# Moving the second lane's rotation to ScalarE and GpSimd in the opening of an attention and MLP kernel

**Trace summary.** How to read it: one execution, slowest core, us unless ns; L and a number is a source line. 1 busy time by engine, 2 the same in 40 slices (tenths; PEclk the granted TensorE clock), 3 DMA queues, 4 the chain that set the end, 5 groups by cost and what they waited for, 6 DMA issues and landing times.

```text
span 317.9 us, 7156 instructions; the slowest of 8 cores (315.0 to 317.9 us)
## 1 busy us (share of the span) xinstructions
PE 278.1 (87%) x2486; PEld 173.7 (55%) x2494; DVE 231.0 (73%) x854; ACT 224.8 (71%) x448; POOL 186.9 (59%) x209
## 2 busy tenths in 40 slices
PE   8899889989869789977989989989989999899784
PEld 3455344333514335665656657657657667567573
DVE  6699997888766546797776776766866857966454
ACT  7333277667628887686789699699698798786741
POOL 6527143853343899849869659659659658740010
PEclk9997599999989999999999999999999999999999
DMA  7336565455102000011101111101101101211101
GB/s 165 118 106 153 159 143 155 130 145 159 53 3 99 4 0 19 18 36 41 28 16 34 36 27 38 30 12 39 38 4 41 36 4 41 50 31 29 41 3 33
DMA packets 15315, 18.38 MB, mean 58 GB/s; under 512 B 5013, under 2 KB 10915, under 8 KB 15279
## 3 DMA queue, kind: packets, MB, share of 16 engines
q1 hardware_dynamic: 14863, 17.73, 21.3%
q10 hardware_dynamic: 416, 0.20, 0.2%
HBM read 10.97 MB, written 2.10 MB: 41 GB/s over the span
## 4 chain that ended last, share of the span: by engine, by line
PE 38%; ACT 23%; DVE 17%; issue 11%; POOL 5%; DMA 4%; SPq 1%; another core or an unknown queue 1%; ACTq 0%; POOLq 0%; DVEq 0%
ACT PX L1310 5%; PE ps L479 5%; PE ps L647 5%; DVE ps L953 5%; PE ps L589 4%; PE ps L764 3%; PE ps L544 3%; DVE PX L1017 3%; PE ps L698 3%; PE ps L662 3%; PE ps L561 3%; ACT L1206 2%; PE ps L682 2%; ACT RAW L1300 2%; PE ps L541 2%
## 5 line engine op out<-in xcount | busy, mean ns | idle before, releaser
L953 DVE CUSTOM_DVE_ANT_0 ps<-ps,causal 128x512 f32<-128x512 f32 (+3 forms) x128 | 59.5, 519 | 10.3 <-PE ps L544 9.1
L1536 POOL TENSOR_TENSOR inv<-ss,nhalf 128x16 f32<-128x16 f32 x16 | 46.9, 2929 | 1.3
L1552 POOL TENSOR_TENSOR RS<-RAW,rot 128x512 f32<-128x512 f32 x32 | 41.1, 1290 | 1.8 <-ACT RAW L1300 1.7
L1310 ACT ACTIVATE PX<-PX,nm 128x128 f32<-128x128 f32 x128 | 39.1, 392 | 0.0
L544 PE MATMUL ps<-KA,QA 96*128 96x512 bf16 (+1 forms) x112 | 31.4, 337 | 5.2 <-DVE nmax L953 4.4
L561 PE MATMUL ps<-QA,KA 128*128 128x384 bf16 (+3 forms) x120 | 30.3, 305 | 4.2 <-ACT PT L1264 2.1
L1264 ACT ACTIVATE opened<-ps 128x512 f32<-128x512 f32 (+1 forms) x48 | 23.3, 533 | 13.3 <-PE ps L561 11.1
L1017 DVE CUSTOM_DVE_ANT_0 PX<-ps,band 128x128 f32<-128x128 f32 x128 | 28.2, 285 | 5.6 <-PE ps L682 5.5
L1264 ACT ACTIVATE PT<-ps 128x512 f32<-128x512 f32 (+1 forms) x48 | 23.1, 532 | 12.1 <-PE ps L561 7.3
L647 PE MATMUL ps<-wqkv,ZT 128*128 128x512 f32 x64 | 30.8, 603 | 0.9 <-ACT ZT L1275 0.9
L1300 ACT COPY RAW<-ps 128x1024 f32<-128x1024 f32 x16 | 16.2, 1012 | 16.9 <-PE ps L647 16.9
(11 more groups left out here) (157 smaller groups left out, 699.5 us busy)
## 6 DMA issues: line engine op xcount, KB each, us to landing
V_even<-V_odd SPq DMA_DIRECT2D x32, 130.0 KB, 2.3
QA<-parts SPq DMA_DIRECT2D x24, 96.0 KB
KA<-parts SPq DMA_DIRECT2D x24, 96.0 KB
wqkv<-in_wqkv SPq DMA_DIRECT2D x2, 768.0 KB, 5.2
parts<-opened SPq DMA_DIRECT2D x2, 384.0 KB, 2.8
parts<-opened SPq DMA_DIRECT2D x6, 128.0 KB
w<-in_w SPq DMA_DIRECT2D x1, 682.0 KB
RS<-in_head_rope SPq DMA_DIRECT2D x1, 512.0 KB, 4.3
```

The lines of the kernel that those rows point to most:

```text
L953: ins = v.tensor_tensor_reduce(for_max(x)[:, c0:c0 + w], for_max(x)[:, c0:c0 + w], causal[:, S - w:S], -1.0, -NEG, ALU.add, ALU.min, nmax[ ...
L1310: ins = a.activation(PX[:, h * P:(h + 1) * P], PX[:, h * P:(h + 1) * P], ACT.Exp, bias=nm[:, h:h + 1], scale=-1.0)
L1536: g.tensor_tensor(inv[m % 2][:, :], ss[:, :], nhalf[:, :], ALU.pow).then_inc(inv_ready, 1)
L1552: ins = g.tensor_tensor(turned[:, w, :, :, :], by_half[:, w, :, :, :], table[:, w, :, :].unsqueeze(1).to_broadcast([P, H2, 2, E2 // 2]), A ...
```

**Timings so far.**

- time, median of 3 runs: 321.13 us (320.7 to 321.35)
- profiled execution: its own time: 319.67 us
- its span on the slowest core: 317.9 us (315.0 to 317.9 over the cores)
- PE busy: 278.1 us (87%)
- DVE busy: 231.0 us (73%)
- ACT busy: 224.8 us (71%)
- POOL busy: 186.9 us (59%)
- chain of waits, shares of the span: PE 38%, ACT 23%, DVE 17%, issue 11%, POOL 5%, DMA 4%
- TensorE's granted clock, 20 to 30 us, 30 to 40 us, 40 to 60 us: 0.87, 0.50, 0.97

**Reference program.**

```python
# x: (16, 512, 128)
x = x + attn(_layernorm(x))       # 16 heads of width 8, causal, rotary by pairs, softmax, @ wo.T
x = x + ffn(_layernorm(x))        # two layers of local attention (8 heads of 64, window 64) and a gated MLP

def attn(x, wq, wk, wv, wo):
    q, k, v = split_heads(x @ wq.T), split_heads(x @ wk.T), split_heads(x @ wv.T)
    q = q * cos + rotate_half(q) * sin
    k = k * cos + rotate_half(k) * sin
    scores = einsum('bhqd,bhkd->bhqk', q, k) / sqrt(hd)
    pattern = softmax(where(causal_mask, min, scores))
    return einsum('bhqk,bhkd->bhqd', pattern, v) merged @ wo.T
```

**Patch.**

`normalise(0)` moves ahead of `open_moments(1)`, and each half of `head_rotate` goes behind its `open_low`. VectorE no longer has the second lane's products by cos and sin: ScalarE copies its projections from PSUM to `RAW` (`second_over`), and GpSimd does the products and sums from there (`second_sums`). GpSimd's `second_parts` and ScalarE's `open_middle(1, w)` come at step 15, behind the first unit's maxima. TensorE projects the second lane's k behind step 2 and its values behind step 5. The rows of unit 0's maxima are issued on ScalarE's queue instead of SyncE's.

```diff
--- before.py
+++ after.py
@@ -374,7 +374,8 @@
                     lay_out(u + 2)
                 u = unit_at(x, TURN_MAX)
                 if u is not None:
-                    lay_maxima(u)
+                    if u:
+                        lay_maxima(u)
                     if u == 0:
                         for w in range(2):
                             store(1, w)
@@ -531,7 +532,7 @@
                     pe.wait_ge(v1_ready[0], 1)
                 if x == UNIT_STEPS:
                     for w in range(2):
-                        pe.wait_ge(roped[LANES - 1][w], 2)
+                        pe.wait_ge(roped[LANES - 1][w], 1)
                 pe.wait_ge(*past(maxed, x - 2 if x < ALONE else x - 1))
                 dst, base = for_max(x), SEG[CHUNKS[c][0]][0]
                 for r in CHUNKS[c]:
@@ -815,14 +816,15 @@
             warm_up(WARM_BETWEEN)
             for w in range(2):
                 open_project(0, w)
+            head_project()
             open_turn(1)
-            head_project()
             open_values(0)
-            for w in range(2):
-                open_project(1, w)
+            open_project(1, 0)
             for x in range(ALONE):
                 attention_step(x)
                 if x == 2:
+                    open_project(1, 1)
+                if x == 5:
                     open_values(1)
             for s in range(FIRST_SLOT, LAST_SLOT):
                 before, now, after, third = (ITEM_AT.get(s + n) for n in (-1, 0, 1, 3))
@@ -916,14 +918,10 @@
 
 
             def open_rotate(z, w):
-                if z:
-                    v.wait_ge(parts[z - 1], w + 1)
                 v.wait_ge(proj[z], 2 * w + 1)
                 v.tensor_tensor(rope_t[w], ps[:, 2 * w, :], cos1, ALU.mult).then_inc(roped[z][w], 1)
                 v.wait_ge(proj[z], 2 * w + 2)
                 v.tensor_tensor(rope_s[w], ps[:, 2 * w + 1, :], sin1, ALU.mult).then_inc(roped[z][w], 1)
-                if z:
-                    return
                 v.wait_ge(roped[z][w], 2)
                 v.tensor_tensor(rope_t[w], rope_t[w], rope_s[w], ALU.add).then_inc(rope_sum[z], 1)
 
@@ -937,12 +935,11 @@
                                 ALU.subtract).then_inc(parts[z], 1)
 
 
-            def head_rotate():
+            def head_rotate(w):
 
                 v.wait_ge(masks_in, 16 * N_MASKS)
-                for w, heads in enumerate((QB, KB)):
-                    v.wait_ge(proj[0], 4 + w + 1)
-                    v.tensor_tensor(heads, ps[:, 5 + w, :], head_tables[:, w, :], ALU.mult).then_inc(heads_ready, 1)
+                v.wait_ge(proj[0], 4 + w + 1)
+                v.tensor_tensor((QB, KB)[w], ps[:, 5 + w, :], head_tables[:, w, :], ALU.mult).then_inc(heads_ready, 1)
 
             def row_maxima(x):
                 h, c = chunk_at(x)
@@ -1122,8 +1119,8 @@
             for e in range(RING - 1):
                 v.memset(QA[e][P // 2:P, :, :].bitcast(F32), 0.0).then_inc(cleared, 1)
             open_moments(0)
+            normalise(0, in_rstd, in_ln)
             open_moments(1)
-            normalise(0, in_rstd, in_ln)
             v.wait_ge(rope_in, 16 * 2)
             for w in range(2):
                 open_rotate(0, w)
@@ -1131,9 +1128,7 @@
                 open_rest(0, w)
             for w in range(2):
                 open_low(0, w)
-            head_rotate()
-            for w in range(2):
-                open_rotate(1, w)
+                head_rotate(w)
             for x in range(ALONE):
                 attention_step(x)
             for s in range(FIRST_SLOT, LAST_SLOT):
@@ -1235,6 +1230,11 @@
                 a.wait_ge(part_res[z], w + 1)
                 a.copy(qkp[z][:, w, 1, :], rope_s[w]).then_inc(part_mid[z], 1)
 
+            def second_over(w):
+
+                a.wait_ge(proj[1], 2 * w + 2)
+                a.copy(RAW[w], ps[:, 2 * w:2 * w + 2, :].rearrange("p n c -> p (n c)")).then_inc(roped[1][w], 1)
+
             def open_v(z):
                 a.wait_ge(made, N_MADE)
                 a.wait_ge(v1_done[z], 1)
@@ -1247,6 +1247,11 @@
                 if u:
                     a.wait_ge(nm_laid[(u - 1) % RING], 16 * SPLIT * ((u - 1) // RING + 1))
                 a.copy(NMT[:, :], m_ps[:, 0:S // 2].bitcast(BF16)).then_inc(nmt_ready, 1)
+                if u == 0:
+                    a.wait_ge(nmt_ready, 1)
+                    for part in range(SPLIT):
+                        a.dma_start(QA[0][MAX_ROWS + part:MAX_ROWS + part + 1, :, :],
+                                    NMT[part * H1:part * H1 + UNIT, :]).then_inc(nm_laid[0], 16)
 
             def heads_over(u):
                 a.wait_ge(pv_done, u + 1)
@@ -1377,16 +1382,22 @@
             clear_rest()
             open_xt(0)
             gather_heads()
-            for z in range(LANES):
-                for w in range(2):
-                    open_high(z, w)
-                    if z + w == 0:
-                        open_xt(1)
-                for w in range(2):
-                    open_middle(z, w)
-                open_v(z)
+            for w in range(2):
+                open_high(0, w)
+            open_middle(0, 0)
+            open_xt(1)
+            open_middle(0, 1)
+            open_v(0)
+            for w in range(2):
+                second_over(w)
+            for w in range(2):
+                open_high(1, w)
+            open_v(1)
             for x in range(ALONE):
                 attention_step(x)
+                if x == TURN_MAX:
+                    for w in range(2):
+                        open_middle(1, w)
             for s in range(FIRST_SLOT, LAST_SLOT):
                 before, now, after, second_next, third = (ITEM_AT.get(s + n) for n in (-1, 0, 1, 2, 3))
                 first, second = GATES_AT.get(s), DOWN_AT.get(s)
@@ -1465,12 +1476,21 @@
                                           ALU.subtract, ALU.mult)
                 ins.then_inc(in_ln[z], 1)
 
-            def second_parts():
+            def second_sums():
 
                 z = LANES - 1
                 for w in range(2):
-                    g.wait_ge(roped[z][w], 2)
+                    g.wait_ge(roped[z][w], 1)
+                    g.wait_ge(parts[z - 1], w + 1)
+                    g.tensor_tensor(rope_t[w], RAW[w][:, 0:S], cos1, ALU.mult).then_inc(roped[z][w], 1)
+                    g.tensor_tensor(rope_s[w], RAW[w][:, S:2 * S], sin1, ALU.mult).then_inc(roped[z][w], 1)
+                for w in range(2):
+                    g.wait_ge(roped[z][w], 3)
                     g.tensor_tensor(rope_t[w], rope_t[w], rope_s[w], ALU.add).then_inc(rope_sum[z], 1)
+
+            def second_parts():
+
+                z = LANES - 1
                 for w in range(2):
                     g.wait_ge(part_hi[z], w + 1)
                     g.tensor_tensor(rope_s[w], rope_t[w], qkp[z][:, w, 0, :], ALU.subtract).then_inc(part_res[z], 1)
@@ -1565,9 +1585,12 @@
             for z in range(LANES):
                 root(z, in_var, in_rstd)
             second_normalise()
-            second_parts()
+            g.wait_ge(rope_in, 16 * 2)
+            second_sums()
             for x in range(ALONE):
                 attention_step(x)
+                if x == TURN_MAX:
+                    second_parts()
                 if x == TURN_MAX + (L + 1) * UNIT_STEPS:
                     scale_tables()
             g.wait_ge(tables, 1)
```

More of the change, by code:

```diff
@@ L1466, in second_normalise @@
                 ins.then_inc(in_ln[z], 1)
+            def second_sums():
[5 more added lines that the diff above has]
+                    g.tensor_tensor(rope_s[w], RAW[w][:, S:2 * S], sin1, ALU.mult).then_inc(roped[z][w], 1)
+                for w in range(2):
+                    g.wait_ge(roped[z][w], 3)
+                    g.tensor_tensor(rope_t[w], rope_t[w], rope_s[w], ALU.add).then_inc(rope_sum[z], 1)
             def second_parts():
                 z = LANES - 1
-                for w in range(2):
-                    g.wait_ge(roped[z][w], 2)
-                    g.tensor_tensor(rope_t[w], rope_t[w], rope_s[w], ALU.add).then_inc(rope_sum[z], 1)
                 for w in range(2):
```

**Outcome.** Run time went up by 0.56%.

The changed kernel takes 322.55 us (median of 6 runs, 322.28 to 323.72), the kernel before 320.98 us in the same session (6 runs, 320.7 to 321.35). The medians are 1.57 us apart. The ratio is 1.0056, with a 95% interval of 1.0039 to 1.0073: slower, by little but clear of the noise. Some executions of a kernel are slowed as a whole, with a lower clock on one or both halves of the chip; all times here are medians of the other, fast executions.

A forecast was written before the change was run, and what follows sets the result against it. The prediction took a chain of waits between engines and SyncE's DMA queue, no engine full, as the bound. About 2 us gained early become a longer TensorE stall, net -0.5 to +0.5 us: 320.8 us, range 318.7 to 322.6.

The forecast's parts named there:

- Normalising the first lane first: In the opening, VectorE no longer waits 1.54 us for the second lane's X before normalising the first: saves about 1.8 us.
- These 2 us: At the first unit's maxima, which GpSimd took up at 31.13: ready about 2 us sooner, and so the first exponentials.
- The net of that path: At TensorE's stall for the second rows of maxima: the 2 us gained become a longer stall, net -0.5 to +0.5 us.
- Parts at 36.3 and rows at 42.0 us: GpSimd's last part at about 36.3 us, plus 5.7 us of stores and layings on SyncE's queue: rows at 42.0 against 41.71.
- The landing: The second rows' landing, 2.86 us after their last issue, ended TensorE's stall before and was to stay its end.
- The second step that failed: TensorE's clock, at half speed from 30 to 40 us already: a further drop was left out of the net.
- the case on the other side: The longer stall drops TensorE's clock for some more us and the time ends at 322.6 us; slower had chance 0.28.

**Why the prediction was wrong.**

It forecast 320.8 us, no clear change, for what became 322.55 us, slower by 0.56%. Step by step:

- Normalising the first lane first was to save 1.8 us, and this with the second lane's rotation taken off VectorE was to bring unit 0's maxima (those of the first four heads) 2 us sooner. The mechanism held. The size held only between the slowest cores: VectorE's first product came 1.6 us sooner (11.07 against 12.68), and GpSimd took up the maxima 2.1 us sooner (29.00 against 31.13). The wait of 1.54 us for X that the forecast read was that of one core; on the others it was 0 to 0.8 us, and over the eight cores the gains were 0.8 and 1.3 us.
- These 2 us were not to last, because unit 1's rows of maxima (those of the next four heads, which TensorE waits for) leave on SyncE's queue behind the second lane's stores, and those wait for GpSimd. This is what happened. The queue was idle from 32.0 to 35.77 us; before, the parts had been ready 6.5 us before the queue came to them (28.98 against 35.52).
- The net of that path, -0.5 to +0.5 us, is the first step that failed. Parts at 36.3 and rows at 42.0 us were forecast; the last part came at 36.85 and the rows left at 42.66 on the slowest core, 42.51 over the eight. They were set against 41.71 us before, again the latest core; the mean before was 41.09. So the rows left 1.4 us later, not 0.3. The landing was taken as unchanged, 2.86 us; it was 3.31. On the slowest cores TensorE went on at 47.36 instead of 45.97 us, 1.4 us late.
- The second step that failed put TensorE's clock at nothing in the sum and kept its fall for the case on the other side. The longer wait was foreseen; that it costs clock was set aside. On six of eight cores a wait of 2.7 to 4.3 us was followed by 3.4 to 6.8 us at half clock, and the metric is the slowest core, so two cores that escape (316.9 and 316.7 us against 319.9 to 320.8) do not help. The time given for that case, 322.6 us, is almost the one measured, but no sum led to it: that they agree is luck.

The main cause of the measured outcome is that unit 1's rows of maxima reach TensorE late, and that the longer wait costs most cores their clock. The rows are late because SyncE's queue issues in order, and the stores ahead of them waited for the second lane's parts. Two parts of the change had to come together for that. Moving the rotation to GpSimd, with its splitting behind the first unit's maxima, used up the parts' 6.5 us of slack; the three issues of unit 0's rows, moved to ScalarE, stood 2.4 us ahead of its part of the splitting and took it beyond. With only these issues put back on SyncE's queue, and the rotation left where the change put it, the stores left when they had before (34.66 against 34.74 us, means) and the kernel took 320.35 us; with the changed kernel's next laying of q and k (unit 3's) issued ahead of the stores, into the idle stretch, it took 320.72. The kernel before took 320.74 beside both. And holding the queue up by three small issues, 1.0 to 1.3 us, in the kernel before, with nothing of the change, gave 322.44 us against 320.97.

How much is the rows' own and how much the clock's can be read at the end of the first attention, where GpSimd takes a root for the first lane's next normalisation. It came 3.2 us later in the changed kernel (91.19 against 88.03, means of the profiled executions). The rows left 1.4 us later (42.51 against 41.09). The other 1.7 us came behind them, on the six cores that fell to half clock: there the root followed the rows by 49.4 us (91.96 against 42.55), on the two that did not by 46.5 (88.91 against 42.39), and in the kernel before by 46.9. The profiled execution of the kernel before was a quick one, so the medians differ by less, 1.57 us.

Keeping the clock at that one place did not win the loss back. With the wait filled by 14 matmuls no core fell to half clock at 46 us, but five fell between 90 and 99 us, and the time was 323.05 us. Why a core falls there in one execution and not in the next was not settled: the kernel before has it on three of eight cores, the changed one on two, the one with unit 0's rows back on SyncE's queue on one, and the one with the laying ahead of the stores on six.

The Trainium skill, in "TensorE: Matmul & The Clock Gate", section "Terms", describes a monitor that watches how busy TensorE is and gates its clock. The trace agrees as far as it goes: 0.50 was granted from within the idle stretch on core 5, and 1.00 throughout on core 0, whose stretch was shorter.

Why did nothing come of the earlier start even where the loss was mended? The end of this stage hangs on SyncE's queue, not on VectorE: on every core of every kernel measured whose clock held behind unit 1's rows, the root came 46.3 to 47.7 us after they were issued. With lane 0 normalised first alone, its stores left 0.2 us sooner (means), but the laying of `KA` (the DMAs that write k from DRAM into `KA`), which waits for their landing, began at 23.59 us instead of 23.44, and the queue was full from there; the kernel took 320.40 us beside 320.74, an interval of the ratio that holds 1. The part that was to shorten that queue, unit 0's rows on ScalarE's queue, cost most when made alone, 323.50 us against 320.97: the rows then travel beside the laying's data and land up to 5.37 us after their last issue began. In the changed kernel SyncE's queue stood idle at that time, and TensorE had them at 36.23 us on core 5, 3.1 us after the last issue began at 33.15. The Trainium skill, in "DMA: Bandwidth & Descriptors", section "Issuing engines are not separate DMA queues", says that DMAs started by different engines run on the same 16 DMA engines and interleave. These landings agree with it, though not on every core: one core had its rows in 2.12 us with a laying beside them.

**What to carry to other kernels.**

When work is moved off a full engine, follow its result to the next in-order queue and ask what stands behind it there: here the moved work had 6.5 us of slack, two moves together took more, and a load that had nothing to do with it came late. Look for the hole that a late producer leaves in such a queue; putting ready work into it, or taking what stands ahead of the producer's last step away, gave the loss back here. A small transfer on a second queue saves the first queue's issue time only, and it can land late if the first queue sends large ones meanwhile. Read a wait on every core before it enters a sum: the slowest core's can be the exception. And where the metric is the slowest of eight cores, price what a longer wait may cost in clock: here it cost six of eight.

**What the runs showed of the hardware.**

- The same three small DMAs (`QA<-NMT`, unit 0's) took 1.9 us to issue on SyncE's queue, and 2.3 to 3.5 us on ScalarE's.
- On ScalarE's queue they landed 2.1 to 5.4 us after the last issue began, the longest while SyncE's queue was sending large ones.
- TensorE's granted clock fell from 1.00 to 0.50 within an idle stretch of 3.60 us on one core and stayed at 1.00 through one of 1.31 us on another, in the same execution. Avoiding one fall by filler work was followed by a fall elsewhere on five of eight cores.
